# Selective scan with a mixture of experts: gate and up products with hidden units on the partitions, one table step, and a small product on GpSimd

### What does this kernel compute?

```python
x = x + scan(layernorm(x))       # delta = softplus(...); h = exp(delta*A)*h + delta*u*B; y = sum_n h*C + u*D
x = x + experts(layernorm(x))
# experts: router logits -> the two best of 8 -> rows sorted by expert
gate_out   = ragged_dot(sorted_xs, w_gate)                    # rows x 512 by 512 x 1024
activation = gelu(gate_out[:, 0, :]) * gate_out[:, 1, :]
expert_outputs = ragged_dot(activation, linear)               # rows x 512 by 512 x 512
out = expert outputs * scale * combine weight, added back to each row
```

### Which lines change?

Three things are changed. The product of the negated mean and the reciprocal deviation (`nmr`) is made on GpSimd, behind the reciprocal deviation, in place of VectorE; the statistics of the next chunk's rows start two steps sooner (`DV_ST` 14 to 12). The table of a batch is made in one step in place of three. In the gate and up products the weights are the stationary operand and the tile's 128 rows move, so the result has hidden units on the partitions; `act` has that form and two buffers, and it goes into the down product as it stands. The transposes of `act`, their PSUM turn and the copy into `aT` are gone. The plan of the pieces is worked out anew with 24 + 1 passes per tile in place of 26.

```diff
-        aT = sb("aT", [P, KB, P])
-        act = sb("act", [P, H])
+        act = sb("act", [P, 2, H // P, P])
...
-        SP_XIN, DV_ST, GP_R, DV_N, AC_XN, PE_U, AC_U = 2, 14, 24, 20, 22, 29, 30
+        SP_XIN, DV_ST, GP_R, AC_XN, PE_U, AC_U = 2, 12, 24, 22, 29, 30
...
-        PASSES = [2] * KB + [1] + [2] * KB + [1] + [2] * KB
+        PASSES = [2] * 2 * KB + [1] + [2] * KB
...
-            passes += 5.4 * (s == at["dv_route"]) + 4.4 * (s == at["dv_place"]) + 4.4 * (s - at["dv_table"] in range(3))
+            passes += 5.4 * (s == at["dv_route"]) + 4.4 * (s == at["dv_place"]) + 13.4 * (s == at["dv_table"])
...
+                gp.tensor_scalar(nmr[:, which], mv[:, which, :, 0], -1.0, None, ALU.mult).then_inc(S[mid], 1)
...
+                gp.wait_ge(S[ready], count)
+                gp.tensor_tensor(nmr[:, which], nmr[:, which], rstd[:, which], ALU.mult).then_inc(S[shifted], 1)
...
-            def copy_aT(g):
-                full(ac, "aT", g)
-                if g >= 1:
-                    full(ac, "o", g - 1)
-                nc.scalar.copy(aT[:].rearrange("p k t -> p (k t)"), ring_bank("aT", g)[:]).then_inc(free("aT", g), 1)
...
-            def shift(which, signal, ready, count):
-                dv.wait_ge(S[signal], count)
-                V.scalar_tensor_tensor(nmr[:, which], mv[:, which, :, 0], -1.0, rstd[:, which], ALU.mult, ALU.mult)\
-                 .then_inc(S[ready], 1)
...
-                    if s - at["dv_table"] in range(3) and c >= 1:
-                        table(c, s - at["dv_table"])
+                    if s == at["dv_table"] and c >= 1:
+                        table(c)
...
-            def transpose_act(g):
-                taken_away(pe, "up", g)
-                to = begin("aT", g)
-                for k in range(KB):
-                    last = nc.tensor.transpose(to[:, k * P:(k + 1) * P], act[:, k * P:(k + 1) * P], ident[:])
-                ended(last, "aT", g)
...
-                last = nc.tensor.matmul(ring_bank("up" if half else "gate", g)[:], xT[:, g % 2, k, :],
-                                        w_gu[:, g % 2, k, half * H:(half + 1) * H], start=k == 0, stop=k == KB - 1)
+                for k in range(KB):
+                    last = nc.tensor.matmul(ring_bank(what, g)[:, j * P:(j + 1) * P],
+                                            w_gu[:, g % 2, k, half * H + j * P:half * H + (j + 1) * P], xT[:, g % 2, k, :],
+                                            start=k == 0, stop=k == KB - 1)
...
-                    taken_away(pe, "aT", g)
-                last = nc.tensor.matmul(ring_bank("o", g)[:], aT[:, k, :], down_w[b][:, k, :], start=k == 0, stop=k == KB - 1)
+                    taken_away(pe, "up", g)
+                last = nc.tensor.matmul(ring_bank("o", g)[:], act[:, g % 2, k, :], down_w[b][:, k, :], start=k == 0, stop=k == KB - 1)
```

More of the change, by code:

```diff
@@ L157, in selective_scan_moe_kernel @@
         ring = bank[DAR + HTR:] + da + hT
-        assert len(bank) - DAR - HTR == RING and DAR + HTR == TB
+        assert H // P == KB and len(bank) - DAR - HTR == RING and DAR + HTR == TB
         S = {n: sem(n) for n in (
@@ L179, in wait @@
                 eng.wait_ge(S[name], count)
-        EPI = dict(dv_st=3, sp_x1=7, gp_r=14, dv_n=10, ac_n=12, gp_rms=15, gp_tag=16, pe_x2=14, ac_x2=15, pe_lgT=19,
+        EPI = dict(dv_st=3, sp_x1=7, gp_r=14, ac_n=12, gp_rms=15, gp_tag=16, pe_x2=14, ac_x2=15, pe_lgT=19,
                    ac_lgT=23, pe_lg=24, dv_route=25, ac_ex=26, pe_rank=26, dv_place=28, dv_table=30, gp_rows=35, per=1)
-        EPI_FIRST = dict(dv_st=3, sp_x1=7, gp_r=13, dv_n=9, ac_n=10, gp_rms=14, gp_tag=15, pe_x2=11, ac_x2=12, pe_lgT=14,
+        EPI_FIRST = dict(dv_st=3, sp_x1=7, gp_r=13, ac_n=10, gp_rms=14, gp_tag=15, pe_x2=11, ac_x2=12, pe_lgT=14,
                          ac_lgT=16, pe_lg=17, dv_route=18, ac_ex=19, pe_rank=19, dv_place=21, dv_table=22, gp_rows=28, per=2)
-        EPI_END = dict(dv_st=3, sp_x1=10, gp_r=7, dv_n=7, ac_n=7, gp_rms=7, gp_tag=8, pe_x2=8, ac_x2=8, pe_lgT=9,
+        EPI_END = dict(dv_st=3, sp_x1=10, gp_r=7, ac_n=7, gp_rms=7, gp_tag=8, pe_x2=8, ac_x2=8, pe_lgT=9,
                        ac_lgT=9, pe_lg=10, dv_route=10, ac_ex=10, pe_rank=11, dv_place=11, dv_table=12, gp_rows=12, per=TB)
-        SP_XIN, DV_ST, GP_R, DV_N, AC_XN, PE_U, AC_U = 2, 14, 24, 20, 22, 29, 30
+        SP_XIN, DV_ST, GP_R, AC_XN, PE_U, AC_U = 2, 12, 24, 22, 29, 30
         PE_RK, AC_RK, PE_CB, AC_CB, PE_CT, AC_CT, SP_B = 37, 41, 42, 46, 47, 48, 47
@@ L205, in selective_scan_moe_kernel @@
         AC_AHEAD = 2
-        PASSES = [2] * KB + [1] + [2] * KB + [1] + [2] * KB
+        PASSES = [2] * 2 * KB + [1] + [2] * KB
         PIECES, SLOT = len(PASSES), sum(PASSES)
-        ACT_T, UP, ROWS_T, DOWN = KB, KB + 1, 2 * KB + 1, 2 * KB + 2
+        UP, ROWS_T, DOWN = KB, 2 * KB, 2 * KB + 1
         FIRST_SLOT = 2 * UNITS + 36
@@ L281, in selective_scan_moe_kernel @@
             pieces_at.setdefault(st, []).append((g, r))
-        gelu_step = [piece_step[g, ACT_T] + 1 for g in range(TILES)]
+        gelu_step = [piece_step[g, UP - 1] + 1 for g in range(TILES)]
         gate_step = [max(gelu_step[g] + 2, piece_step[g, ROWS_T - 1] + 1) for g in range(TILES)]
         xT_step = [piece_step[g - 1, ROWS_T] + 1 for g in range(TILES)]
-        aT_step = [piece_step[g + 1, ACT_T] + 1 for g in range(TILES)]
         y_step = [piece_step[g + 1, PIECES - 1] + 1 for g in range(TILES)]
-        assert all(gate_step[g] < piece_step[g + 1, ACT_T] for g in range(TILES))
-        gelu_at, gate_at, xT_at, aT_at, y_at = ({st: g for g, st in enumerate(steps)}
-                                                for steps in (gelu_step, gate_step, xT_step, aT_step, y_step))
+        assert all(gate_step[g] < piece_step[g + 1, DOWN] for g in range(TILES))
+        gelu_at, gate_at, xT_at, y_at = ({st: g for g, st in enumerate(steps)}
+                                         for steps in (gelu_step, gate_step, xT_step, y_step))
         add_at = {st + GP_ADD: g for g, st in enumerate(y_step)}
@@ L360, in selective_scan_moe_kernel @@
                     take_turn(st, gelu_step[g], "gate", g)
-                if r == ACT_T and g > 0:
-                    take_turn(st, aT_step[g - 1], "aT", g - 1)
                 if r == UP and g < TILES:
@@ L517, in _, with inverse_root @@
         def _(gp):
-            def inverse_root(which, signal, mid, ready, count):
+            def inverse_root(which, signal, mid, ready, shifted, count):
                 gp.wait_ge(S[signal], count)
+                gp.tensor_scalar(nmr[:, which], mv[:, which, :, 0], -1.0, None, ALU.mult).then_inc(S[mid], 1)
                 gp.tensor_scalar(var_eps[:, which], mv[:, which, :, 1], LN_EPS, None, ALU.add).then_inc(S[mid], 1)
-                gp.wait_ge(S[mid], count)
+                gp.wait_ge(S[mid], 2 * count)
                 gp.tensor_tensor(rstd[:, which], var_eps[:, which], neg_half[:], ALU.pow).then_inc(S[ready], 1)
+                gp.wait_ge(S[ready], count)
+                gp.tensor_tensor(nmr[:, which], nmr[:, which], rstd[:, which], ALU.mult).then_inc(S[shifted], 1)
             def inverse_rms(c):
@@ L594, in _ @@
             assert own.k == IDENT
-            inverse_root(0, "var_ready", "var_eps_ready", "rstd_ready", 1)
+            inverse_root(0, "var_ready", "var_eps_ready", "rstd_ready", "stats_ready", 1)
             gp.memset(before[:], 1.0)
@@ L629, in _ @@
                     if s == at["gp_r"]:
-                        inverse_root(1, "var2_ready", "var2_eps_ready", "rstd2_ready", c + 1)
+                        inverse_root(1, "var2_ready", "var2_eps_ready", "rstd2_ready", "stats2_ready", c + 1)
                     if s == at["gp_rms"]:
@@ L645, in _ @@
                     if s == GP_R:
-                        inverse_root(0, "var_ready", "var_eps_ready", "rstd_ready", c + 1)
+                        inverse_root(0, "var_ready", "var_eps_ready", "rstd_ready", "stats_ready", c + 1)
                     if s in range(GP_BASE, GP_BASE + 2 * TB, 2):
@@ L767, in gelu @@
                 full(ac, "gate", g)
-                nc.scalar.activation(act[:], ring_bank("gate", g)[:], ACT.Gelu_apprx_tanh).then_inc(free("gate", g), 1)
+                if g >= 2:
+                    full(ac, "o", g - 2)
+                nc.scalar.activation(act[:, g % 2].rearrange("p k t -> p (k t)"), ring_bank("gate", g)[:],
+                                     ACT.Gelu_apprx_tanh).then_inc(free("gate", g), 1)
                 nc.scalar.preload_act_table_set("natural_log_exp_and_others")
-            def copy_aT(g):
-                full(ac, "aT", g)
-                if g >= 1:
-                    full(ac, "o", g - 1)
-                nc.scalar.copy(aT[:].rearrange("p k t -> p (k t)"), ring_bank("aT", g)[:]).then_inc(free("aT", g), 1)
             def weigh(g):
@@ L811, in _ @@
                     copy_xT(xT_at[st])
-                if st in aT_at:
-                    copy_aT(aT_at[st])
                 if st in y_at:
```

(64 more changed lines are left out.)

### Where does the old version spend its time?

One profiled execution on the slowest core, in us unless ns is written; L12 is line 12 of the kernel. 1 busy time (PEld: TensorE's weight loads), 2 busy tenths in 40 slices (PEclk: granted clock), 3 DMA queues, 4 the chain that ended last, 5 costly groups with the idle time before them and its releaser, 6 DMA issues.

```text
span 1537.4 us, 18788 instructions
## 1 busy us (share of the span) xinstructions
PE 1330.9 (87%) x5072; PEld 707.4 (46%) x5072; DVE 1111.8 (72%) x1563; ACT 903.3 (59%) x1425; POOL 1018.9 (66%) x880
## 2 busy tenths in 40 slices
PE   3587786648989998999899989998979999999996
PEld 2344443324554555445544544454435444444443
DVE  1998997999999998999999989998899300000000
ACT  4577666435765676568656866586555435444442
POOL 6999889868966995699669966997584331111111
PEclk9799898658999999999999999999999999999998
DMA  3112221335696779677957695778686799999994
GB/s 113 42 34 70 69 84 37 95 114 194 199 303 210 250 226 298 188 255 223 318 183 255 220 310 177 255 223 301 186 271 199 276 362 355 328 328 328 333 323 129
DMA packets 152457, 332.86 MB, mean 217 GB/s; under 512 B 31328, under 2 KB 31840, under 8 KB 152352
## 3 DMA queue, kind: packets, MB, share of 16 engines
q1 hardware_dynamic: 136288, 293.57, 55.4%
q0 software_dynamic: 16064, 38.09, 11.1%
HBM read 284.62 MB, written 47.00 MB: 216 GB/s over the span
## 4 chain that ended last, share of the span: by engine, by line
PE 35%; POOL 25%; issue 16%; DVE 16%; ACT 6%; DMA 1%; DVEq 0%; POOLq 0%; SPq 0%; ACTq 0%
PE bank L1175 18%; POOL dbu L557 14%; PE bank L1186 9%; DVE x L890 6%; DVE h L876 6%; PE bank L1107 3%; POOL x L579 2%; POOL delta L561 2%; POOL du L565 2%; POOL sorted_rows L543 2%; POOL x L575 2%; PE bank L1136 1%; POOL out L586 1%; ACT L769 1%; PE bank L1166 1%
## 5 line engine op out<-in xcount | busy, mean ns | idle before, releaser
L557 POOL TENSOR_TENSOR dbu<-du,brep 128x512 f32<-128x512 f32 x512 | 674.4, 1435 | 113.2 <-DVE h L876 110.6
L876 DVE TENSOR_TENSOR_SCAN h<-bank,state,dbu 128x512 f32<-128x512 f32 x512 | 647.6, 1272 | 66.3 <-ACT bank L717 33.3
L717 ACT ACTIVATE bank<-delta,a_neg 128x512 f32<-128x512 f32 x512 | 352.6, 691 | 380.9 <-DVE h L876 379.1
L1175 PE MATMUL bank<-w_gu,xT 128*128 128x512 f32 x1136 | 541.1, 599 | 4.0 <-ACT ysb L781 4.0
L1107 PE MATMUL bank<-ident,h 128*128 128x128 f32 x2048 | 339.1, 293 | 117.7 <-DVE x L890 88.1
L1107 PEld LDWEIGHTS bank<-ident,h 128*128 128x128 f32 x2048 | 259.6, 150 | 384.2 <-issue 177.9
L890 DVE SCALAR_TENSOR_TENSOR x<-bank,ct,x 128x512 f32<-128x512 f32 x452 | 328.3, 727 | 27.2 <-PE bank L1107 27.1
L586 POOL DMA_INDIRECT out<-ysb,aux x71 | 112.5, 1584 | 275.0 <-ACT ysb L781 218.9
L1175 PEld LDWEIGHTS bank<-w_gu,xT 128*128 128x128 f32 x1136 | 199.4, 191 | 192.1 <-issue 185.3
L990 DVE TENSOR_TENSOR act<-act,bank 128x512 f32<-128x512 f32 x71 | 48.4, 681 | 285.1 <-PE bank L1175 285.1
L1186 PE MATMUL bank<-w_down,aT 128*128 128x512 f32 x432 | 214.1, 609 | 23.4 <-issue 20.5
(11 more groups left out here) (133 smaller groups left out, 1103.4 us busy)
## 6 DMA issues: line engine op xcount, KB each, us to landing
w_gu<-expert_weights SPq DMA_DIRECT2D x71, 2048.0 KB, 9.2
w_down<-expert_weights SPq DMA_DIRECT2D x54, 1024.0 KB, 7.9
brep<-b_rows SPq DMA_DIRECT2D x128, 256.0 KB, 5.2
xt<-sorted_rows SPq DMA_DIRECT2D x71, 256.0 KB, 7.1
delta<-expert_weights SPq DMA_DIRECT2D x17, 1024.0 KB, 9.5
x_in<-x SPq DMA_DIRECT2D x8, 1024.0 KB, 8.0
out<-x SPq DMA_DIRECT2D x8, 1024.0 KB, 11.6
aux<-sorted_rows SPq DMA_DIRECT2D x142, 0.5 KB, 6.1
```

What stands on the lines that cost most here:

```text
L557: gp.tensor_tensor(dbu[:, st % BR], du[:, c % 2, k], brep[:, m % BRR], ALU.mult).then_inc(S["dbu_ready"], 1)
L717: nc.scalar.activation(da[st % DAR][:], delta[:, c % 2, k], ACT.Exp, scale=a_neg[:, k, n:n + 1])\
L876: V.tensor_tensor_scan(h[:, m % HG, k], da[st % DAR][:], dbu[:, st % BR], state[:, n, k:k + 1], ALU.mult, ALU.add).then_inc(S["scan_done"], 1)
L1175: last = nc.tensor.matmul(ring_bank("up" if half else "gate", g)[:], xT[:, g % 2, k, :], w_gu[:, g % 2, k, half * H:(half + 1) * H], start ...
```

### What were the times without the change?

| what | value |
|---|---|
| median of three runs | 1538.99 us (1536.9 to 1541.17) |
| profiled execution, its own time | 1539.11 us |
| span of the profiled execution | 1537.4 us |
| busy share TensorE / VectorE / ScalarE / GpSimd | 87% / 72% / 59% / 66% |
| weight loads of TensorE | 46% |
| gate and up products (L1175) | 1136 matmuls, 541.1 us |
| transposes of the activation (L1166) | 284 matmuls |
| copies of the transposed activation (L775, ScalarE) | 71, 41.3 us |
| data moved | 332.86 MB, 217 GB/s on average |

### Faster or slower?

Run time went down by 2.4%.

The changed kernel takes 1502.87 us (median of four runs, 1500.87 to 1503.8) against 1539.97 us before on the same chip: a ratio of 0.976, 95% interval 0.9742 to 0.9779, or 37 us less. The profiled execution took 1502.63 us, with a span of 1500.6 us. That is twice the gain of 18 us that was forecast, and outside the range.

What follows compares the result with a forecast made beforehand. TensorE was taken to bound the last fifth, with VectorE and TensorE both tight during the scan. Gains of 12 us after the scan, about 1 us in the last tile and 5 us in the scan gave 1539 - 18 = 1521 us, between 1508 and 1541.

Steps and rivals of the forecast that it cites:

- lies on no path at the end: Tiles after the scan: removing ScalarE's copy behind the transposes was said to gain nothing there; no size was given.
- The small product on GpSimd ... I count as zero: In the scan: moving the product of negated mean and reciprocal deviation off VectorE was priced at zero.
- The merged table I count as zero: A batch's table made in one step in place of three: priced at zero.
- The tiles after the scan: 12 us forecast: After the scan: some 28 tiles each save 0.44 us of TensorE's transposes, 12 us in all.
- the last one: Very last tile: its down product no longer waits for the transposed copy, about 1 us more gain.
- the side of the risk: After the scan: weight loads in the open at 0.19 us would lose 5 us a tile, about 1680 us; slower 0.16.
- no loss: Gate and up products: 64 passes of 128 columns cost the same as 16 of 512, about 0.11 us a pass.
- The row that the forecast leaned on: The kernel's one fp32 product of that form: eight passes start within 1.7 us, taken as showing that 333 ns loads hide.
- In the scan 43 tiles free 19 us of TensorE, of which perhaps a quarter comes through: In the scan: TensorE time freed by removing transposes gains 5 us, as VectorE is nearly full.
- The transfers: After the scan: transfers would have to go from 327 to some 341 GB/s and may keep part of the gain.

### Why the forecast had the side right and the size wrong

**The main cause of the 37 us is that a copy of 0.58 us a tile is gone from ScalarE, an engine busy for 59% of the span: put back by itself, it costs 18 us by the medians and 21.5 us by the profiled executions.** Of the 37 us (1540.0 to 1502.9), the scan gave 31.8 us and the tiles after it 5.0 us. The new form of the gate and up products alone gave 23 us (1513.6 us), 21.9 us of them in the scan. With ScalarE's copy alone put back to it, without use, the kernel took 1531.4 us, and the scan's last product started at 1185.2 us, against 1163.7 us without the copy and 1185.6 us before the change. With TensorE's transposes alone put back it started at 1168.8 us, and in the old form of the products without transposes and copy at 1168.6 us: without the copy 1163.7 to 1168.8 us, with it 1185.2 and 1185.6 us. The forecast said that this copy "lies on no path at the end". That is true of the end (347.1 us with the copy put back, 347.6 us without), and the step that failed was to ask it of the end only.

How so short a copy can cost so much is seen in ScalarE's timeline in the kernel before, at one tile of the scan:

```profile
703.13 0.61 ACT L775 COPY aT<-bank 128x512 f32<-128x512 f32 x1
703.75 1.28 ACT L766 ACT_TABLE_LOAD   x1
705.05 0.60 ACT L768 ACTIVATE act<-bank 128x512 f32<-128x512 f32 x1
705.66 1.28 ACT L769 ACT_TABLE_LOAD   x1
...
708.63 0.69 ACT L717 ACTIVATE bank<-delta,a_neg 128x512 f32<-128x512 f32 x1
```

and in VectorE's:

```profile
709.36 1.28 DVE L876 TENSOR_TENSOR_SCAN h<-bank,state,dbu 128x512 f32<-128x512 f32 x1 [1.99 <-ACT bank L717]
```

ScalarE works through its list in order and makes the scan's decay only two steps ahead; VectorE's scans start 1.84 us apart there, so that is about 3.7 us. The copy, two table loads and the gelu make a block of 3.8 us, here with softplus work behind it, and VectorE, the fullest engine, stands for 1.99 us. With the new form alone such waits fell from 21.5 to 11.8 us between 300 and 1150 us, and came back to 21.7 us with the copy.

How the 21.9 us divide is seen in VectorE's busy time up to the end of the scan's last product (the third figure with a count), before, with the new form alone, and with the copy put back to it:

```profile
0.00:1186.90 1186.90, 997.18 (x4099) 548.45 (x4100) 1076.66 (x1472) 754.50 (x1243) 953.69 (x827) 0.93 0.59 191
...
0.00:1165.00 1165.00, 978.47 (x5990) 710.07 (x5991) 1064.40 (x1472) 735.20 (x1201) 953.59 (x827) 0.94 0.60 195
...
0.00:1186.50 1186.50, 992.14 (x5990) 716.88 (x5991) 1073.50 (x1472) 755.35 (x1243) 955.25 (x827) 0.93 0.59 191
```

With the new form VectorE is idle for 9.6 us less and busy for 12.3 us less; with the copy both come back (12.4 and 9.1 us). The idle part is the wait for the decay: 33.3 us in this stretch before, 23.7 us with the new form, 34.2 us with the copy put back. Most of the busy part is the stalls of VectorE's small product, which fell by themselves from 30.5 to 19.7 us and were 30.8 us with the copy; why they follow the copy wasn't shown.

That the copy weighs as much in the whole change is inferred: it was put back to the new form alone only. Beside the moved small product, where these stalls are gone, the same form still brought the scan's last product from 1174.6 to 1153.1 us, 21.5 us sooner, 16.9 us of them less idle time of VectorE, of which 12.4 us were the wait for the decay.

TensorE gained too: its waits for ScalarE's copies of the normed rows went from 14.2 to 0.7 us between 300 and 1150 us, and came back in part, to 8.4 us. Before the change its timeline had

```profile
619.73 1.07 PE L1136 MATMUL bank<-u,wr 128*8 128x512 f32 x2 [3.25 <-ACT u L748]
620.73 2.07 PE L1175 MATMUL bank<-w_gu,xT 128*128 128x512 f32 x2
622.60 1.06 PE L1107 MATMUL bank<-ident,h 128*128 128x128 f32 x4
```

After 3.25 us without work, four transposes took 1.06 us, against 0.60 us elsewhere: the granted clock between 622 and 624 us was 0.50, so TensorE was at 1.2 GHz in place of 2.4 GHz. After the change, at the same steps, nothing waited and they took 0.60 to 0.66 us. But little of this reached the scan: VectorE's waits for TensorE's transposes of `h` were 24.1 us before the scan's end, 22.0 us with the new form and 23.6 us with the copy put back.

**"The small product on GpSimd ... I count as zero": it gave 8 us alone** (1528.6 us, ratio 0.9938, interval 0.9908 to 0.9967). The product of negated mean and reciprocal deviation had been priced at nothing. On VectorE its 16 operations of 128 x 4 elements held the engine for 30.5 us. One of them began at 618.84 us and stood for 4.72 us, until GpSimd's run of four products (618.03 to 623.52 us) ended. Made on VectorE in four one-column operations, with the reciprocal deviation as a scalar operand, it took 9.1 us in all and the kernel 1527.3 us, so it isn't GpSimd's taking the work that counts, but that VectorE no longer reads two tensors from SBUF at that place; an operation of the same kind with one of its tensors in PSUM took 0.73 us beside the same GpSimd run. The Trainium skill has this rule: "SBUF — State Buffer", section "Who interferes with whom", says that a VectorE instruction with two SBUF inputs contends with a GpSimd instruction that reads SBUF, and calls what they share an exclusive lock. This case's trace agrees on who contends, the one-column runs (0.2 us each) bearing it out; but it shows the loser standing through the rest of one GpSimd instruction and the three behind it, 4.72 us, and not through one of 1.37 us (5.49 / 4). Only a third of the 30.5 us came through: up to the scan's end VectorE was busy for 26.5 us less, but idle for 15.5 us more.

**"The merged table I count as zero" was right, by luck.** With the table left in three steps the rest of the change takes 1503.2 us, against 1502.9 us with it. That isn't because the table does nothing: in one step it cuts VectorE's busy time in the scan by 11.2 us, but VectorE's idle time grows by 12.0 us. Alone, on the old form, one step costs 20 us: the transposes of the normed rows then wait 4.19 us in each of four chunks for a PSUM bank that a gelu still holds.

**The tiles after the scan: 12 us forecast, and about 1 us for the last one; 5.0 us measured.** The mechanism was right (the transposes are gone, 0.44 us a tile, and in the old form without them a tile does take 10.73 us), and so was the side of the risk: 0.19 us weight loads stay hidden behind passes of 0.11 us. The term that was mis-sized is "no loss" for the short passes. They take 7.14 / 64 = 0.1116 us each, against 6.86 / 64 = 0.1072 us for the same columns in long ones, 0.28 us a tile: 28 x (0.44 - 0.28) is 4.5 us. What is left for the last tile, 0.5 us, is less than the 1.5 us by which the same end differs between two executions (346.8 and 348.3 us). The row that the forecast leaned on, eight passes within 1.7 us at half clock, can't tell 0.1116 from 0.1072 us, and 64 passes in 28 tiles multiply the difference to 28 x 0.28 = 7.8 us. That those eight ran at half clock was read from their pace alone; the trace's granted clock reads 1.00 in that stretch (13 to 16 us).

**"In the scan 43 tiles free 19 us of TensorE, of which perhaps a quarter comes through" had the wrong engine.** The removed transposes were to pay in the scan by the time that they free on TensorE. With 0.44 us of TensorE time a tile freed in place of 0.16 (the old form, its transposes left out) the scan ended no sooner (1168.6 against 1163.7 us), and with the 19 us of transposes put back to the new form it ended only 5.1 us later; neither difference is clear of the spread between executions. The transfers took none of the gain: at 333 GB/s TensorE was still never idle between 1300 and 1400 us.

### What carries over to other kernels?

An engine's busy share doesn't tell whether a removed instruction matters: look at what stands behind it in that engine's list, and at who waits for it, in each stage by itself. A tiny VectorE operation with a mean of microseconds is standing for something; look for such rows where GpSimd is at work, and give the operation one tensor input and a scalar operand, or move it. Parts of a change that is laid out by a fixed plan of steps aren't to be priced one by one on the old plan: the same table step cost 20 us in one company and nothing in another.

### What did the hardware show that was not expected?

- Passes of 128 fp32 columns with a weight load each follow at 111.6 ns, where 512 columns took 4 x 107.2 ns: a short pass costs some 4 ns more, although a load of 0.19 us would not fit into it by itself.
- A VectorE operation with two SBUF inputs stood through the rest of one GpSimd product and the three that followed it (4.72 us), not only the one that was running.
- After TensorE's waits of 3.25 and 4.19 us the granted clock was 0.50 in the microseconds that followed (622 to 624 and 664 to 668 us), and four transposes took 1.06 and 1.11 us against 0.60 us.
